# Down products and gated up rows inside the feed-forward iterations, and the fold in the experts' block

## Chip, cores and metric

The kernel runs on all eight cores of one Trainium2 chip. Every core gets the same program and the same inputs, turned so that its own two batches come first. The metric is the device time of the slowest core in microseconds (us). Three executions took 691.05, 691.91 and 693.23 us; the median is 691.91.

## The reference

x has 16 batches of 256 tokens of width 128. The output is x after two gated blocks, each with a layer norm modulated by vectors made from `c`:

```python
h = layernorm(x) * (1 + ca) + sa
x = x + ga * encoder(h)        # linear attention (16 heads, 64 features), then a feed-forward part
h = layernorm(x) * (1 + cb) + sb
x = x + gb * peer(h)           # product-key experts
```

- The encoder: q, k, v; features exp(projection - norm - max); kv sums; attention output; layer norm; `elu(out1 @ W1 + b1) @ W2 + b2` with 512 hidden units; layer norm.
- The experts: `q = h @ w_q` is normalised over ALL 4096 tokens (mean and variance of each of 2048 columns, gamma, beta), then compared with 32 keys in each of 8 heads and 2 halves. The 8 best sums of pairs choose 8 of 1024 experts per head. With `a_e = gelu(h . down_e)` the output is the sum over the chosen experts of softmax weight times `a_e` times `up_e`.

Because of the statistics over all tokens, every core carries all 16 batches through the encoder. It does the experts for its own two batches (four tiles of 128 tokens) only.

## The kernel before

Five phases follow each other, each in one block; at the end of a block all engines meet.

1. `setup` turns and multiplies weights.
2. `keys_phase` makes features of the keys for the 16 batches, and the sums. It also turns the modulation vectors into rows (`ROWS_KEYS`, `ROWS`) and stores them in the DRAM tensor `mod_rows`, whose rows are later loaded with a broadcast to all partitions.
3. `queries_phase` (L757) goes over 32 tiles n of 128 tokens. In iteration `it` TensorE (`body`, L1079) makes q and the scores of tile `it`, transposes the normalised features of tile `it - 3` and multiplies them with kv (the attention output, L1106). In the same block runs the feed-forward part, `ffn_programs` (L1112).
4. `fold_phase` (L1511) makes mean and variance of the 2048 columns from the covariance of h2, and folds the normalisation into the keys: `wkey` (128 x 512) and the offset row `bkey`.
5. `experts_phase` (L1689) goes over the four tiles: scores, top 8 by Max8 on VectorE, one-hot matrices, scatter matmuls on TensorE, a product with the activations, and the combining matmuls with `upg`, the gated up rows.

The order on each engine is the order of the program; engines meet only by semaphores. `two_sweeps` (L65) joins attention and feed-forward: iteration `it` of the attention is issued, and from `it = 32` on behind it feed-forward iteration `it - 32`:

```python
for it in range(start + BATCH + lag):
    if it < count:
        first(it, it % 2, it // 2)
    if it >= start:
        second(it - start)
```

VectorE has 38 attention iterations, TensorE 35, ScalarE 39 and GpSimd 37, so the last ones overlap the feed-forward part ("the overlap").

A feed-forward iteration i works on several batches. TensorE (`body`, L1441): first product (W1) of batch i-1, transpose of x1 of batch i (`turn_x1`, L1415), covariance of i-5 (L1427), second product (W2) of batch i-2 (L1402, which waits for hid), and the turned weights of `W_AT`. ScalarE: z of i-1, two forms of o1 of batch i, exp, residual. VectorE (L1249 on): statistics of the second product of i-3, `hidden` of i-2 (L1209), `modulate` of i-4 (h2, L1234 and L1238), the gated sum of i-3 (L1219, L1224), statistics of x. GpSimd (L1299 on): for batch i-3 the reciprocal root of the first variance (L1279, L1281), a difference for o1 (L1289), an addition of a row (L1297), the second root, then in iterations 4 to 13 an iota. There are 21 iterations, 0 to 20.

From feed-forward iteration 17 on (`EXPERTS`) TensorE also makes the down products of one own tile each (L1469, 8 experts blocks of 128) in the banks of the first product, and ScalarE puts Gelu on them (L1371). The last of the four is in iteration 20.

In the fold, VectorE scales the identity with the gate (L1634), TensorE multiplies it with ones (L1597) so that the gate stands in every partition, ScalarE keeps it, and GpSimd makes the gated up rows, batch 0 ahead of its powers, batch 1 behind them (L1561). The offset products for `bkey` (L1625) come behind all key products. In the experts VectorE begins with a memset of `wb` (L1770).

The attention's buffers hold: `qf` three slots of 4 KB per partition, `ksb` two; `o1s`, `o1T` and `act_e` lie where hT was.

## Time and profile before

| | |
|---|---|
| median of 3 runs | 691.91 us |
| the profiled execution, its own time | 691.53 us |
| its span, first to last instruction (core 1, the slowest) | 689.7 us |
| spans of all cores | 685.5 to 689.7 us |
| busy: TensorE matmul, VectorE, GpSimd, ScalarE | 584.7, 552.0, 467.4, 376.2 us |
| TensorE's granted clock, mean of core 1 | 0.900 of full speed |

Times in the rows below are counted from the start of the span. PE is TensorE's matmul, PEld its weight load, DVE VectorE, ACT ScalarE, POOL GpSimd. An idle time in brackets stands in front of the instruction, with what ended it. Tiles named `late_` and `w_` live in several phases; those of the feed-forward part are `ffn_`, and its products in PSUM carry the names of the attention's banks (`qry_`).

### The profile page before, as it was taken

How to read it: one execution, taken by the hardware profiler on the slowest of the kernel's cores; microseconds unless marked ns; L12 is line 12 of the kernel's file. 1: busy time of each engine (PE TensorE's matmuls, PEld its weight loads, DVE VectorE, ACT ScalarE, POOL GpSimd, SP SyncE). 2: the span in 40 equal slices, each digit the busy share in tenths (PEclk: the TensorE clock that was granted, in tenths of full speed). 3: DMA queues.
4: the chain of work that ended last, by engine and by line, in shares of the span. 5: the costliest groups of instructions: out<-in, count | busy, mean ns of one | idle time of the engine just before them, and what ended most of it. 6: DMA issues, size and time to landing. Idle time of an engine off the chain costs nothing. (4 is left out here: it accounts for less than half of the span.)

```text
span 689.7 us, 11941 instructions; the slowest of 8 cores (685.5 to 689.7 us)
## 1 busy us (share of the span) xinstructions
PE 584.7 (85%) x3672; PEld 460.6 (67%) x3672; DVE 552.0 (80%) x1545; ACT 376.2 (55%) x721; POOL 467.4 (68%) x554
## 2 busy tenths in 40 slices
PE   3779999999997699999999999978888867736566
PEld 3656666666664488887788778777777767234565
DVE  1467888888874899999999999956989957799954
ACT  2546757676763466766666666667766620212321
POOL 2357687777763578888888878845777635268780
PEclk8689999999999999999999999999999997555555
DMA  7400000000000110101100011600111100000000
GB/s 186 119 29 10 15 9 15 14 13 16 9 1 0 66 61 33 32 31 41 53 32 31 32 53 37 203 1 11 43 44 46 47 0 1 1 1 0 5 4 9
DMA packets 18431, 23.36 MB, mean 34 GB/s; under 512 B 2560, under 2 KB 13488, under 8 KB 18240
## 3 DMA queue, kind: packets, MB, share of 16 engines
q1 hardware_dynamic: 18368, 22.60, 11.4%
q8 instruction: 30, 0.49, 0.3%
q14 instruction: 33, 0.27, 0.2%
HBM read 22.21 MB, written 0.38 MB: 33 GB/s over the span
## 5 line engine op out<-in xcount | busy, mean ns | idle before, releaser
L944 POOL TENSOR_TENSOR qry_weigh<-qry_qf,qry_ksb 128x512 f32<-128x512 f32 x64 | 95.8, 1496 | 0.2 <-ACT qry_qf L994 0.2
L994 ACT ACTIVATE qry_qf<-qry_qf 128x512 f32<-128x512 f32 x64 | 40.5, 632 | 71.8 <-DVE qry_qf L870 71.1
L1106 PEld LDWEIGHTS qry_pO<-w_G,qry_qnT 128*128 128x128 f32 x512 | 62.1, 195 | 11.4 <-ACT qry_qnT L1022 9.8
L1106 PE MATMUL qry_pO<-w_G,qry_qnT 128*128 128x128 f32 x512 | 65.2, 281 | 4.3 <-ACT qry_qnT L1022 4.3
L948 POOL TENSOR_TENSOR qry_wsum<-qry_weigh 128x256 f32<-128x256 f32 x64 | 61.5, 960 | 5.0
L580 POOL TENSOR_TENSOR key_half<-key_sq 128x256 f32<-128x256 f32 x64 | 46.7, 730 | 26.6 <-ACT key_sq L707 26.6
L643 PE MATMUL key_pG<-key_arg,w_h 128*128 128x512 f32 x128 | 60.3, 593 | 2.3 <-ACT key_arg L713 2.3
L458 DVE TENSOR_REDUCE key_rmax<-key_pD 128x1 f32<-128x512 f32 x64 | 43.9, 686 | 18.6 <-PE key_pD L98 18.6
L882 DVE SCALAR_TENSOR_TENSOR qry_qn<-qry_qf,qry_den 128x1024 f32<-128x1024 f32 x32 | 50.7, 1585 | 1.3 <-DVE qry_den L879 0.2
L707 ACT ACTIVATE key_sq<-key_pK 128x512 f32<-128x512 f32 x64 | 37.9, 593 | 20.8 <-PE key_pK L98 17.4
L936 POOL TENSOR_TENSOR qry_shift<-qry_sq 128x256 f32<-128x256 f32 x32 | 23.6, 736 | 36.9 <-ACT qry_sq L984 29.6
L475 DVE TENSOR_TENSOR key_arg<-key_pD,key_diag 128x512 f32<-128x512 f32 x64 | 44.2, 691 | 2.2
L870 DVE TENSOR_TENSOR qry_qf<-qry_pD,qry_off 128x512 f32<-128x512 f32 x64 | 44.2, 691 | 2.2
L854 DVE TENSOR_REDUCE qry_shift<-qry_pD 128x8 f32<-128x512 f32 x64 | 43.1, 674 | 1.1 <-PE qry_pD L98 1.1
L592 POOL TENSOR_TENSOR key_kfs<-key_arg 128x512 f32<-128x512 f32 x32 | 40.4, 1283 | 5.2 <-ACT key_arg L713 5.2
L724 ACT ACTIVATE w_G<-key_pG 128x512 f32<-128x512 f32 x32 | 19.2, 599 | 41.4 <-PE key_pG L643 41.4
L713 ACT ACTIVATE key_arg<-key_arg,key_ncmax 128x1024 f32<-128x1024 f32 x32 | 36.6, 1147 | 9.4 <-DVE key_ncmax L511 9.2
L465 DVE TENSOR_REDUCE key_diag<-key_half 128x8 f32<-128x256 f32 x64 | 26.5, 414 | 15.8 <-POOL key_half L580 15.8
L866 DVE TENSOR_REDUCE qry_off<-qry_shift 128x8 f32<-128x264 f32 x64 | 35.5, 555 | 4.4 <-POOL qry_shift L936 1.4
L1330 ACT ACTIVATE late_z<-qry_pK,w_b1p 128x256 f32<-128x256 f32 x64 | 25.1, 477 | 24.2 <-PE qry_pK L98 24.2
L1065 PE MATMUL qry_pS<-w_Wvo,w_G 128*64 128x128 f32 x512 | 35.5, 282 | 2.8 <-ACT w_G L999 2.0
L96 PE MATMUL key_pK<-w_Wk_high,w_hT_high 128*128 128x512 f32 x64 | 34.5, 539 | 2.0 <-POOL w_hT_low L596 2.0
(311 smaller groups left out, 1806.4 us busy)
## 6 DMA issues: line engine op xcount, KB each, us to landing
qry_ksb<-ks_rows SPq DMA_DIRECT2D x16, 512.0 KB, 3.8
late_rows<-mod_rows SPq DMA_DIRECT2D x16, 256.0 KB, 3.3
w_x<-in_L_attn_x SPq DMA_DIRECT2D x4, 512.0 KB, 8.2
key_rows<-mod_rows SPq DMA_DIRECT2D x16, 128.0 KB, 2.9
late_wq<-in_L_ffn_w_q SPq DMA_DIRECT2D x1, 1024.0 KB, 13.2
w_G<-in_L_attn_Wk SPq DMA_DIRECT2D x1, 512.0 KB, 3.2
w_G<-in_L_attn_Wq SPq DMA_DIRECT2D x1, 512.0 KB, 6.8
w_G<-in_L_attn_Wv SPq DMA_DIRECT2D x1, 512.0 KB, 7.8
```

Source lines behind the costliest of these rows:

```text
L458: nc.vector.tensor_reduce(rmax[:, q, 2 * j + u:2 * j + u + 1], pD[u][:], AX.X, MAX).then_inc(dash_max, 1)
L475: nc.vector.tensor_tensor(arg[:, q, j, u * 512:(u + 1) * 512].rearrange("p (h m) -> p h m", m=M), pD[u][:].rearrange("p (h m) -> p h m", m ...
L580: nc.gpsimd.tensor_tensor(half[:, u, :, :], heads[:, :, 0:DH // 2], heads[:, :, DH // 2:DH], ADD).then_inc(sq_halved, 1)
L592: nc.gpsimd.tensor_tensor(kfs[:, cols], arg[:, q, 0, cols], arg[:, q, 1, cols], ADD).then_inc(kfs_ready, 1)
L643: last = nc.tensor.matmul(pG[u][:], h[:, b, j, :], arg[:, q, j, u * 512:(u + 1) * 512], start=(j == 0), stop=(j == JT - 1))
L854: nc.vector.tensor_reduce(shift[u][:, :, (DH // 2, DH)[u]], pD[u][:].rearrange("p (h m) -> p h m", m=M), AX.X, MAX).then_inc(dash_max, 1)
L870: nc.vector.tensor_tensor(heads, pD[u][:].rearrange("p (h m) -> p h m", m=M), bc(off[:, u, :], 2, M), SUB).then_inc(arg_ready, 1)
L882: nc.vector.scalar_tensor_tensor(qn[:, n % 2, :].rearrange("p (h m) -> p h m", m=M), qf[:, n % 3, :].rearrange("p (h m) -> p h m", m=M), E ...
L944: nc.gpsimd.tensor_tensor(weigh[:, cols], qf[:, n % 3, cols], ksb[:, b % 2, cols], MUL).then_inc(weighed, 1)
L948: nc.gpsimd.tensor_tensor(wsum[:, heads, 0:M // 2], parts[:, :, 0:M // 2], parts[:, :, M // 2:M], ADD).then_inc(w_halved, 1)
L994: nc.scalar.activation(part, part, ACT.Exp).then_inc(exp_ready, 1)
L1106: last = nc.tensor.matmul(pO[:, 0, 0:D], qnT[:, p, :], kv[:, b, p, :], start=(p == 0), stop=(p == PAIRS - 1))
```

## The change

- `two_sweeps` issues the feed-forward iteration ahead of the attention's on TensorE, ScalarE and GpSimd; on VectorE too, from the third joint iteration on. TensorE's attention output moves behind the next feed-forward iteration (36 iterations instead of 35). To make room, `o1s` goes to the third slot of `qf`, `o1T` and the gate rows to the first slot of `ksb`. The second product of batch 1 waits for the copies of all transposed features.
- The down products are made in feed-forward iterations 6 to 13, half a tile (four matmuls) each, ahead of the second product; ScalarE copies them. One Gelu over all four tiles follows in iteration 17.
- The gate becomes a seventh row of `mod_rows`, loaded by two DMAs; GpSimd makes the gated up rows in iterations 14 to 17, two pieces of 128x256 in each.
- One turned weight (k = 3) goes from iteration 1 to 2, k = 4 from 2 to 3, k = 6 from 3 to 4.
- The fold and the experts share one block; the first scores wait for `wkey`, their second matmul for `bkey`. Offset products are issued by group, one iteration behind the key products. The memset of `wb` goes into the experts' iteration 1.

```diff
-def two_sweeps(first, count, start, second, lag):
+def two_sweeps(first, count, start, second, lag, leads=0):
     for it in range(start + BATCH + lag):
+        if it >= max(start, leads):
+            second(it - start)
         if it < count:
             first(it, it % 2, it // 2)
-        if it >= start:
+        if start <= it < leads:
             second(it - start)
...
-            two_sweeps(body, TILES + 6, TILES, ffn_vector(dve), FFN_LAG)
+            two_sweeps(body, TILES + 6, TILES, ffn_vector(dve), FFN_LAG, leads=TILES + 2)
...
                 n = it - 3
+                if it > TILES:
+                    output(n - 1)
                 if inside(n, TILES):
                     pe.wait_ge(qn_ready, n + 1)
...
+                if it < TILES and inside(n, TILES):
+                    output(n)
...
-            two_sweeps(body, TILES + 3, TILES, ffn_tensor(pe), FFN_LAG)
+            two_sweeps(body, TILES + 4, TILES, ffn_tensor(pe), FFN_LAG)
...
-        W_AT = (0, 1, 1, 1, 2, 3, 3)
+        W_AT = (0, 1, 1, 2, 3, 3, 4)
...
-        EXPERTS = BATCH + FIRST
-        pG = pF.rearrange("p f s -> p (f s)").rearrange("p (e t) -> p e t", e=EB)
+        DOWN_FIRST, DOWN_PARTS, PART = 6, 2 * LOCAL_TILES, EB // 2
+        GATE_FIRST, GATE_EACH, GATE_PART = BATCH - 2, 2, 2
...
+                for k in range((it - GATE_FIRST) * GATE_EACH, (it - GATE_FIRST + 1) * GATE_EACH):
+                    if inside(k, LOCAL * EB // GATE_PART):
+                        if k == 0:
+                            pool.wait_ge(loaded, (1 + LOCAL) * 16)
+                        b, first = k // (EB // GATE_PART), k % (EB // GATE_PART) * GATE_PART
+                        nc.gpsimd.tensor_tensor(w["upg"][:, b, first:first + GATE_PART, :], w["up"][:, first:first + GATE_PART, :],
+                                                bc(w["gate_row"][:, b, :], 1, GATE_PART), MUL)
...
-                n = it - EXPERTS
-                if inside(n, LOCAL_TILES):
-                    act.wait_ge(g_ready, n + 1)
-                    A(w["act_e"][:, n, :, :], pG, ACT.Gelu_apprx_tanh).then_inc(gelu_ready, 1)
+                m = it - DOWN_FIRST
+                if inside(m, DOWN_PARTS):
+                    act.wait_ge(d_ready, m + 1)
+                    A(w["act_e"][:, m // 2, m % 2 * PART:(m % 2 + 1) * PART, :], pXf[:], ACT.Copy).then_inc(d_kept, 1)
+                if it == BATCH + FIRST:
+                    act.wait_ge(d_kept, DOWN_PARTS)
+                    A(w["act_e"][:], w["act_e"][:], ACT.Gelu_apprx_tanh)
...
+                if b == 1:
+                    pe.wait_ge(handed["qn_kept"], 2 * TILES)
...
+            def down_products(m):
+                if not inside(m, DOWN_PARTS):
+                    return
+                n = m // 2
+                if m == 0:
+                    pe.wait_ge(w_kept, NB)
+                pe.wait_ge(h2T_ready, n // JT + 1)
+                wait_free(pe, d_kept, m, depth=1)
+                for e in range(PART):
+                    last = nc.tensor.matmul(pXf[:, e, :], w["downT"][:, m % 2 * PART + e, :], w["h2T"][:, n // JT, n % JT * P:(n % JT + 1) * P],
+                                            start=True, stop=True)
+                last.then_inc(d_ready, 1)
...
                 covariance(it - COV)
+                down_products(it - DOWN_FIRST)
                 second(it - SECOND)
...
+            sp.wait_ge(handed["weighed"], 2 * TILES)
+            for b in range(LOCAL):
+                sp.dma_start(w["gate_row"][:, b, :], mod_rows[b:b + 1, 0:D].broadcast_to([P, D])).then_inc(loaded, 16)
...
-            pe.wait_ge(gate_made, LOCAL)
-            for b in range(LOCAL):
-                last = nc.tensor.matmul(pg[:, b, :], w["ones"][:], gate[:, b, :], start=True, stop=True)
-            last.then_inc(gate_spread, 1)
...
-            for it in range(G + 4):
+            for it in range(G + 5):
                 if inside(it, G):
                     columns(it)
                 if inside(it - 4, G):
                     last = keys(it - 4)
+                    if it - 4 == G - 1:
+                        last.then_inc(w_ready, 1)
+                if inside(it - 5, G):
+                    last = offsets(it - 5)
             last.then_inc(w_ready, 1)
-            pe.wait_ge(shift_ready, G)
-            for g in range(QB):
-                last = nc.tensor.matmul(pb[:, g, :], shift[:, g:g + 1], keysT[:, g % PH, :, g // PH], start=True, stop=True)
-            last.then_inc(w_ready, 1)
...
-            V.memset(wb[:], 0.0)
+            fold_vector(dve)
...
+                if it == 1:
+                    V.memset(wb[:], 0.0)
...
+                if n == 0:
+                    pe.wait_ge(wkey_kept, 1)
                 nc.tensor.matmul(sims, w["h2T"][:, n // JT, n % JT * P:(n % JT + 1) * P], w["wkey"][:], start=True, stop=False)
+                if n == 0:
+                    pe.wait_ge(bkey_kept, 1)
```

## Rows read from the trace of the kernel before

**Rows 1.** Stretch, length, busy us of PE, PEld, DVE, ACT, POOL; clock; DMA share, GB/s.

```profile
447.70:478.40 30.70, 24.56 (x192) 23.50 (x192) 17.73 (x47) 20.88 (x45) 14.77 (x21) 0.94 0.01 1
478.40:531.20 52.80, 42.46 (x347) 40.60 (x346) 47.56 (x162) 37.94 (x78) 39.56 (x63) 1.00 0.16 46
```

**Rows 2.** Timeline of the overlap: start us, us, engine, line, operation, count, idle before.

```profile
446.99 0.69 DVE L870 TENSOR_TENSOR qry_qf<-qry_pD,qry_off 128x512 f32<-128x512 f32 x1
449.47 3.38 PE L1106 MATMUL qry_pO<-w_G,qry_qnT 128*128 128x128 f32 x16 [1.80 <-ACT qry_qnT L1022]
452.64 0.63 PE L1415 MATMUL qry_pD<-w_ident,w_h 128*128 128x128 f32 x2
463.69 2.05 PE L1106 MATMUL qry_pO<-w_G,qry_qnT 128*128 128x128 f32 x16 [1.36 <-ACT qry_qnT L1022]
470.09 0.69 DVE L1264 COPY late_wqT<-qry_pS 128x512 f32<-128x512 f32 x1 [6.05 <-PE qry_pS L1458]
478.45 1.19 DVE L1209 SCALAR_TENSOR_TENSOR late_hid<-late_ez,late_z 128x1024 f32<-128x1024 f32 x1
```

**Rows 3.** Timeline of VectorE in feed-forward iterations 12 to 14.

```profile
528.03 0.61 DVE L1219 SCALAR_TENSOR_TENSOR late_yc<-qry_pE,ffn_mv,late_rows 128x128 f32<-128x128 f32 x2 [0.38 <-POOL ffn_rs L1281]
531.23 1.20 DVE L1209 SCALAR_TENSOR_TENSOR late_hid<-late_ez,late_z 128x1024 f32<-128x1024 f32 x1
536.57 1.20 DVE L1209 SCALAR_TENSOR_TENSOR late_hid<-late_ez,late_z 128x1024 f32<-128x1024 f32 x1
538.74 0.60 DVE L1219 SCALAR_TENSOR_TENSOR late_yc<-qry_pE,ffn_mv,late_rows 128x128 f32<-128x128 f32 x2
```

**Rows 4.** Timeline of GpSimd, in the overlap and in iterations 12 to 14.

```profile
447.56 0.72 POOL L948 TENSOR_TENSOR qry_wsum<-qry_weigh 128x256 f32<-128x256 f32 x1
449.79 1.59 POOL L948 TENSOR_TENSOR qry_wsum<-qry_weigh 128x256 f32<-128x256 f32 x1
525.80 1.05 POOL L1308 IOTA late_iotaE<- 128x1024 f16 x1
537.32 0.52 POOL L1279 TENSOR_SCALAR ffn_ve<-ffn_mv 128x2 f32<-128x2 f32 x1
```

**Rows 5.** Groups of instructions (count, busy us, mean ns) and waits (total us, times, longest).

```profile
L1469 PE MATMUL qry_pK<-late_h2T,late_downT 128*128 128x128 f32 x64 | 8.0, 278 | 2.3 <-ACT late_act_e L1371 2.3
...
PE qry_pD L1402 <- DVE late_hid L1209: 7.4, 7, 1.3
```

**Rows 6.** Timeline of the end of the feed-forward block.

```profile
562.58 0.61 DVE L1238 SCALAR_TENSOR_TENSOR late_h<-late_hc,ffn_rs,late_rows 128x128 f32<-128x128 f32 x2
563.91 0.61 PE L1427 MATMUL qry_pO<-late_h 128*128 128x129 f32 x4
564.56 0.29 DVE L1267 COPY w_cov<-qry_pO 128x129 f32<-128x129 f32 x1 [1.37 <-PE qry_pO L1427]
567.34 1.02 ACT L1371 ACTIVATE late_act_e<-qry_pK 128x1024 f32<-128x1024 f32 x1 [2.20 <-PE qry_pK L1469]
```

**Rows 7.** Timeline of the fold and of the first scores behind it.

```profile
570.60 1.22 PE L1597 MATMUL fold_pg<-fold_gate,w_ones 128*128 128x128 f32 x4
577.20 0.15 DVE L1659 TENSOR_TENSOR fold_scale<-fold_gT,fold_inv 128x3 f32<-128x3 f32 x1
582.35 2.29 DVE L1659 TENSOR_TENSOR fold_scale<-fold_gT,fold_inv 128x2 f32<-128x2 f32 x1
585.95 1.86 PE L1625 MATMUL fold_pb<-late_keysT,fold_shift 128*1 128x32 f32 x32
586.05 0.69 DVE L1686 COPY late_wkey<-fold_pw 128x512 f32<-128x512 f32 x1 [0.89 <-PE fold_pw L1614]
588.73 2.05 PE L2017 MATMUL exp_pS<-late_wkey,late_h2T 128*128 128x512 f32 x2 [0.92 <-PEq L1517]
```

**Rows 8.** Timeline of VectorE in the experts.

```profile
589.18 1.76 DVE L1770 MEMSET exp_wb<- 128x2048 uint32 x1 [2.44 <-PEq L1517]
604.84 2.03 DVE L1831 MAX8 exp_kept<-exp_keyv 128x8 uint32<-128x20 f32 x24 [1.50 <-POOL exp_keyv L1916]
```

More of the change, by code:

```diff
@@ L56 @@
 ROWS_KEYS = (SA, CA1)
+ROWS_ALL = (GB,) + ROWS_KEYS + ROWS
 def sweep(eng, n, lag, body):
@@ L781, in queries_phase @@
         qnT = t.sb("qnT", [P, PAIRS, P])
+        w["o1s"] = [nc.alloc_sbuf_tensor_at(f"late_o1s{k}", [P, 2, SEQ], F32R, offset=qf_at + (2 * HM + k * 2 * SEQ) * 4) for k in range(2)]
+        w["o1T"] = nc.alloc_sbuf_tensor_at("late_o1T", [P, SEQ], F32, offset=ksb_at)
+        w["gate_row"] = nc.alloc_sbuf_tensor_at("late_gate_row", [P, LOCAL, D], F32, offset=ksb_at + SEQ * 4)
         pKK = t.ps("pK", [P, 2, 512])
@@ L1459, in body @@
                     last.then_inc(w_turned, 1)
-                n = it - EXPERTS
-                if inside(n, LOCAL_TILES):
-                    pe.wait_ge(z_ready, BATCH * FC)
-                    if n == 0:
-                        pe.wait_ge(h2T_ready, LOCAL)
-                    wait_free(pe, gelu_ready, n, depth=1)
-                    for e in range(EB):
-                        last = nc.tensor.matmul(pG[:, e, :], w["downT"][:, e, :], w["h2T"][:, n // JT, n % JT * P:(n % JT + 1) * P], start=True, stop=True)
-                    last.then_inc(g_ready, 1)
             return body
@@ L1615, in keys, with offsets @@
                 return last
-            for it in range(G + 4):
+            def offsets(k):
+                pe.wait_ge(shift_ready, k + 1)
+                for g in range(QB)[span(k)]:
+                    last = nc.tensor.matmul(pb[:, g, :], shift[:, g:g + 1], keysT[:, g % PH, :, g // PH], start=True, stop=True)
+                return last
+            for it in range(G + 5):
                 if inside(it, G):
@@ L1632, in _ @@
             V.tensor_scalar(moment[:], w["cov"][:, 0:D], N, None, MUL).then_inc(moments, 1)
-            for b in range(LOCAL):
-                V.tensor_scalar(gate[:, b, :], ident[:], w["mod"][:, b, GB:GB + 1], None, MUL).then_inc(gate_made, 1)
             dve.wait_ge(m_turned, 1)
@@ L1724, in experts_phase @@
         pS = [t.ps(f"pS{i}", [P, QB, NK]) for i in range(2)]
+        with ExitStack() as ctx2:
+            t2 = Tools(nc, ctx2, "fold")
+            banks = ([t2.ps(f"pc{i}", [P, 3, D + 1]) for i in range(2)], t2.ps("pm", [P, 512]), t2.ps("pv", [P, 2, QB]),
+                     t2.ps("pw", [P, QB, NK]), t2.ps("pb", [1, QB, NK]))
         pT = t.ps("pT", [P, 4, P], F16)
```

86 lines of the change are left out of this document (35 added, 51 removed).

## The prediction

> **What bounds the kernel now.** I read the stages first (busy time of each engine by stretch), then the timeline around each edit, then waits and groups of instructions for the durations. The stage table [rows 1] has to be read by its holes. The drain of the attention (447.7 to 478.4 us) keeps VectorE busy for only 17.73 of 30.70 us. In the feed-forward iterations (478.4 to 531.2) VectorE works 47.56 of 52.80 us: it is the bound. Behind 553 the last iterations are a chain, and it ends the block; two short blocks follow. Their chains are read step by step in [rows 6, 7].
>
> In the timeline the ELU results (hid) of two neighbouring iterations start at 531.23 and 536.57, with no hole on VectorE between: 5.34 us of its own work [rows 3]. In the iteration before, which has an iota of 1.05 us on GpSimd, the period is 5.82 us (from 525.41), as VectorE waits 0.38 us for GpSimd's reciprocal root before the gated sum [rows 3, 4].
>
> **1. Overlap and order of issue.** The first feed-forward turn needs only the last shifted scores, made at 447.7, yet comes at 452.64, behind attention output 29 [rows 2]; VectorE later waits 6.05 us. Walking the new order from queue to queue with the durations of the same stretch: turn at 447.7, o1 kept by ScalarE at 448.2 to 449.9. Behind those three copies now sits the key total, so the normalising of tile 30 slips by 1.6 us, to 450.2. Output 29 runs 454.4 to 456.4 (2.05 us at full clock, as output 31 shows), tile 31 is normalised by 459.0, two weight copies of 0.69 follow, and hid 0 starts at 460.9, the second product of batch 0 is done at 464.3. Outputs 30 and 31 are still to come: output 30 until 466.8, transposes until 467.8, product 1 until 472.0, two copies until 474.4, output 31 until 475.1. Then hid 2 starts at 476.6 instead of 478.45 [rows 2]. The last weight copy (0.69) has moved into iteration 4, behind it. Net -1.2 us. From both sides: -3.5, if the outputs never stand in front of VectorE; +1.9 and more is the second rival. The new wait for all qnT copies is met by about 469 and TensorE gets there after 469: nothing; were it late, the transposes of tile 31 are what it would stand behind.
>
> **2. Down products inside the iterations.** 64 matmuls of 278 ns, overlapping, took about 2.0 us for 16, so the 8 records (four products in two passes) of half a tile are 1.0 us in each of eight iterations. TensorE waits for hid 7.4 us in 7 iterations of even batches, 1.05 each, and the new products stand just ahead of that wait [rows 5]. They fit, nearly exactly: 0. In the iota iterations the period is half a microsecond longer, so there is more room. Without the cover, 8 x 1.0 = 8 us is the other end; I take 0, for the hole is measured. ScalarE gains a copy of about 0.6 us behind its last step of an iteration, where it then waits for TensorE. The one Gelu over 4096 elements (four times 1.02 us plus the table load) lies at iteration 17, after about 549, while VectorE goes on until 563: free.
>
> **3. The tail.** Now the block ends with the fourth Gelu, 567.34 + 1.02 = 568.36 (the boundary behind it stays). VectorE's own chain is done much earlier: last h2 562.58 + 0.61 = 563.19; TensorE's covariance (0.61) could end at 563.9, were it not behind 16 down products; with the copy of 0.29 the block could end at 564.25. So -4.1 us [rows 6].
>
> **4. Gated up rows inside iterations 14 to 17.** Eight GpSimd products of 128x256, two per iteration, between GpSimd's second reciprocal root and the first of the next iteration. An operation of this size takes about 0.73, so a pair 1.5 us. What does it meet? GpSimd's tiny add at 537.32 took 0.52 instead of 0.22 us: it ended at 537.84, as the hid of 536.57 + 1.20 = 537.77 ended. And the 128x256 sum at 449.79 took 1.59 us behind a VectorE product of two operands; its kind takes 0.72 [rows 3, 4]. The pair would arrive at about 537.0, in the middle of hid, and start at 537.8. It ends at 539.3, the root (1.0) at 540.4, and the gated sum starts then instead of 538.74: +1.65 us. Three iterations have a hid behind the pair (15 to 17): +4.95. In iteration 18 there is none and the root follows at once: +1.35. Sum +6.3 us. The other end is the iota's price: 1.05 us cost 0.48, so 1.5 us cost about 0.93, times four: +3.7, or less, +2.0, if only its 0.48 is paid. I take +6.3, as the sum at 449.79 is the same kind of instruction and the iota reads nothing.
>
> The Trainium skill ("Advanced Engine Details and Errata", GPSIMD Details) says that GpSimd shares an SBUF read and a write interface with VectorE and conflicts with VectorE instructions that have two SBUF inputs. By that rule this move is dear, and the 6.3 above is what it gives; a reader who trusts the iotas instead gets 3.7 or less.
>
> **5. Fold.** The gate row no longer passes through TensorE: its 4 matmuls (from 570.60) stood between the mean product and the columns, and two VectorE scalings ahead of the mean row: -0.45. Beside the second gated-up product VectorE's tiny scale product of 582.35 takes 2.29 us, where one of three columns takes 0.15: -2.14. The wkey copy ends at 586.05 + 0.69 = 586.74; the scores start only at 588.73, behind 1.86 us of offset products, their copy and a block boundary. In one block they start at about 586.85: -1.9. The offsets of the last two groups (10 of 32 products, 0.6) and the copy (0.6) end at about 587.3, before the second score matmul, 2 us after the first. Sum -4.5 us [rows 7]. The gate rows come by two DMAs issued when weighing is done, 80 us before their first use.
>
> **6. The memset of wb** (1.76 us) was hidden while VectorE waited for scores. It goes behind the flags of tile 1, into a wait for GpSimd of 1.50 us: +0.3 [rows 8]. If it held up GpSimd's packing beside it, it would cost 1.5; GpSimd's rows show it held by other VectorE work, so this is the other end. The Trainium skill ("VectorE: DVE Perf Modes", Zero memsets can be issued as uint32) counts one cycle per element; 2048 at 0.96 GHz would be an estimated 2.1 us, and then this edit costs 0.6. The row's 1.76 is shorter, and the sum goes by it.
>
> A seventh row for the keys stage adds a transpose and a wider copy at its start: +0.1, from nothing to 0.3.
>
> **Sum** against the profiled execution (691.53 us, span 689.7): -1.2 + 0 - 4.1 + 6.3 - 4.5 + 0.3 + 0.1 = -3.1, so 688.4. The median of the runs is 0.4 higher, 691.91: **688.8 us**.
>
> **Rivals.**
> - *The gated pieces cost no more than the iotas.* Then +2.0 instead of +6.3: 684.5 us. For it: GpSimd idles over 1 us per iteration; against it: the two held rows.
> - *The attention outputs become the wait (slower).* Three of them now stand behind feed-forward work that waits for hid, and hid stands behind add and normalise, which wait for those outputs: a ring over TensorE and VectorE. At 450 to 453 output 29 took 3.38 us and not 2.05, in a stretch after TensorE had waited 1.80 [rows 2]; if each of three outputs pays 1.3 and VectorE loses another 1.3 per turn of the ring, the overlap costs +6.6 instead of -1.2: 696.6. It is slower than before once the overlap costs more than +1.9.
> - *Gains and costs cancel.* The down products overflow their 1.05 us hole by some 0.3 in eight iterations, +2.4: 691.2. For it: only 0.05 us of room; against: the period is longer in seven of the eight. That the edit doesn't do what it says would look the same: with Gelu late on ScalarE the tail stays, and +4.1 gives 692.9.
>
> **How the numbers follow.** Forecast 0.45, cheap pieces 0.20, cancelling 0.22, ring of outputs 0.13. A change under 0.3% (2.1 us) can't be told from none. Faster by more: most of the forecast's share (0.38) and the cheap pieces: 0.58. Same: the rest of the forecast and cancelling: 0.29. Slower: 0.13. The range takes in the cheap pieces with 0.5 of spread at 684.0 and the cancelling case at 692.9.
>
> **What would show it.** Pieces: the start of the gated sum after its scale root, and hid intervals of 5.34 against 7.0 in iterations 14 to 17. Overlap: the start of hid 2 and the idle time before the attention outputs. Down products: hid intervals in iterations 6 to 13 still 5.82. Tail: the block ends with the covariance copy. Fold: scores 15.3 us after its first instruction instead of 19.8, and no scale product over 0.3 us. The prediction fails if hid intervals grow in iterations 6 to 13, or if hid 2 comes later than before relative to the last shifted scores.

## The result, and the profile after

The changed kernel takes 690.81 us (median of 20 executions), beside 692.73 us for the kernel before in the same sessions (20 executions). The ratio is 0.9974, with a 95% interval of 0.9965 to 0.9983: 1.8 us less of 691.91 (1.2 to 2.4). The forecast was 3.1 us less. The measured median lies inside the stated range, but the gain is below the 2.1 us that the prediction took for the least that can be told from none: what came is what it called "same" (0.29), not "faster" (0.58). Some executions of either kernel are disturbed and take over 710 us; the ratio leaves them out.

The program ends with its slowest core, and the cores differ. The view of the cores, after (span from first to last instruction, mean granted clock of TensorE):

```profile
core 1: 689.1 us, clock 0.894
...
core 6: 684.3 us, clock 0.908
```

I therefore read each landmark on all eight cores. The reference point of each core is the end of its last shifted scores in the attention (447.68 us on core 1 before [rows 2], 449.59 after). The table is worked out from the timelines of VectorE, as means over the cores, in us. "hid 4" is the start of ELU result 4 behind that point. "Tail" runs from the start of hid 13 to the end of the covariance copy, "boundary" from there to the fold's first VectorE instruction, "fold" from there to the experts' first Max8, "experts" from the first Max8 on scores to the start of the last group of them.

```
                            ratio   hid 4   tail  boundary  fold  experts
before                        -     42.40  23.54    4.12   22.66   45.79
after                       0.9974  40.91  29.23    0.31   20.58   46.30
e1 pieces spread            0.9890  41.11  23.19    0.31   20.95   46.29
e2 no pieces                0.9905  40.83  23.08    0.60   21.15   46.30
e3 old order                1.0034  44.20  29.22    0.31   20.77   46.30
e4 pieces in the fold       0.9941  40.57  23.05    0.60   23.37   46.30
e5 fillers                  0.9962  40.52  28.72    0.87   19.14   46.29
e6 old order, old copies    1.0009  42.08  29.23    0.31   20.92   46.30
e7 spread, fold order       0.9875  40.81  23.03    0.31   20.11   45.78
e8 e7 with fillers          0.9851  40.53  22.37    0.87   18.63   45.78
e9 e8, copy moved           0.9876  42.16  22.38    0.87   18.67   45.79
e10 e8, offsets last        0.9845  40.71  22.37    0.87   18.23   45.78
e11 e8, 3 fold fillers      0.9867  41.01  22.38    0.87   18.98   45.79
e12 e10, 1 fold filler      0.9833  40.72  22.38    0.87   17.05   45.79
```

From before to after: overlap -1.49, tail +5.69, boundary -3.81, fold -2.08, experts +0.51. The stretch from hid 4 to hid 13 is 51.39 us before and 51.43 after. The sum is -1.14, and the time fell by 1.8. These means mix clocks. Before, the granted clock fell once within the tail on cores 2, 6 and 7, whose tail is 24.6 us; on the other five it is 22.9. At like clock the tail therefore grew by 6.3 us, not by 5.7.

**Overlap** (answers [rows 2]). Timeline of VectorE on core 1, after: the last shifted scores, then the starts of hid 2, of the last weight copy, and of hid 3 and hid 4.

```profile
448.90 0.69 DVE L879 TENSOR_TENSOR qry_qf<-qry_pD,qry_off 128x512 f32<-128x512 f32 x1
...
476.86 1.19 DVE L1224 SCALAR_TENSOR_TENSOR late_hid<-late_ez,late_z 128x1024 f32<-128x1024 f32 x1
482.24 0.66 DVE L1279 COPY late_wqT<-qry_pS 128x512 f32<-128x512 f32 x1
483.59 1.20 DVE L1224 SCALAR_TENSOR_TENSOR late_hid<-late_ez,late_z 128x1024 f32<-128x1024 f32 x1
...
490.12 1.20 DVE L1224 SCALAR_TENSOR_TENSOR late_hid<-late_ez,late_z 128x1024 f32<-128x1024 f32 x1
```

Hid 2 starts 27.27 us behind the scores, against 30.77 before. From hid 2 to hid 4 it is 13.26 us where it was 12.07: the copy of 0.66 and a longer interval give 1.2 us back.

**Iterations 14 to 18** (answer [rows 3, 4]). Timeline of VectorE and of GpSimd on core 1, after:

```profile
541.57 1.20 DVE L1224 SCALAR_TENSOR_TENSOR late_hid<-late_ez,late_z 128x1024 f32<-128x1024 f32 x1
542.69 1.56 DVE L1249 SCALAR_TENSOR_TENSOR late_hc<-w_x,ffn_mv,late_rows 128x128 f32<-128x128 f32 x2
545.38 0.61 DVE L1234 SCALAR_TENSOR_TENSOR late_yc<-qry_pD,ffn_mv,late_rows 128x128 f32<-128x128 f32 x2 [0.60 <-POOL ffn_rs L1296]
548.57 1.20 DVE L1224 SCALAR_TENSOR_TENSOR late_hid<-late_ez,late_z 128x1024 f32<-128x1024 f32 x1
...
555.26 1.20 DVE L1224 SCALAR_TENSOR_TENSOR late_hid<-late_ez,late_z 128x1024 f32<-128x1024 f32 x1
```

```profile
541.97 2.13 POOL L1335 TENSOR_TENSOR late_upg<-late_up,late_gate_row 128x256 f32<-128x256 f32 x2
544.16 0.22 POOL L1294 TENSOR_SCALAR ffn_ve<-ffn_mv 128x2 f32<-128x2 f32 x1
...
562.16 1.45 POOL L1335 TENSOR_TENSOR late_upg<-late_up,late_gate_row 128x256 f32<-128x256 f32 x2
```

The pair of pieces arrives beside hid and takes 2.13 us; where no hid is beside it, it takes 1.45. The two centrings hc behind hid take 1.56 us, where they otherwise take 0.61, and the gated sum waits for GpSimd's root. From hid 13 to hid 14 it is 7.00 us, from hid 14 to hid 15 6.69; before, these intervals were 5.34 and 5.05.

**The end of the block, and the clock** (answers [rows 6]). Stretches of 3 us on core 1, after; columns as in [rows 1], the third number from the end is the granted clock:

```profile
561.00:564.00 3.00, 0.00 (x0) 0.00 (x0) 2.49 (x10) 0.00 (x0) 2.59 (x6) 1.00 0.00 0
564.00:567.00 3.00, 1.23 (x4) 0.93 (x4) 2.15 (x10) 0.00 (x0) 0.85 (x1) 0.52 0.00 0
...
570.00:573.00 3.00, 1.94 (x8) 1.04 (x6) 0.88 (x5) 0.26 (x2) 0.00 (x0) 0.50 0.01 3
```

TensorE has nothing to do from 561 to 564, for the down products that stood there are done; then its clock is granted at half (0.50 is 1.2 GHz, 1.00 is 2.4). The fold starts so on all eight cores. Before, the clock fell within 1 us of its start on three (1, 3 and 6). On core 4 of the kernel before, in the same view, with the fold from 566.9 on:

```profile
567.00:570.00 3.00, 2.56 (x20) 2.20 (x20) 1.39 (x7) 0.64 (x3) 0.56 (x1) 1.00 0.01 3
```

**Fold** (answers [rows 7]). Timeline on core 1, after: VectorE's last scaled keys, copy of the folded keys and first Max8; then TensorE's last keys (L1624), offsets (L1630) and first scores.

```profile
584.26 0.23 DVE L1677 TENSOR_TENSOR fold_keysS<-late_keysT,fold_scale 128x64 f32<-128x64 f32 x1
...
586.68 0.69 DVE L1699 COPY late_wkey<-fold_pw 128x512 f32<-128x512 f32 x1 [1.93 <-PE fold_pw L1624]
591.54 1.57 DVE L1799 MAX8 exp_sv<-exp_pS 128x8 f32<-128x32 f32 x15 [4.17 <-PE exp_pS L2046]
```

```profile
584.15 1.09 PE L1624 MATMUL fold_pw<-fold_keysS,late_wqT 128*128 128x32 f32 x6
585.18 0.48 PE L1630 MATMUL fold_pb<-late_keysT,fold_shift 128*1 128x32 f32 x6
585.58 1.06 PE L1624 MATMUL fold_pw<-fold_keysS,late_wqT 128*128 128x32 f32 x4
586.58 0.69 PE L1630 MATMUL fold_pb<-late_keysT,fold_shift 128*1 128x32 f32 x10
587.43 2.08 PE L2043 MATMUL exp_pS<-late_wkey,late_h2T 128*128 128x512 f32 x2 [0.16 <-DVE late_wkey L1699]
```

The scale product of 2.29 us is gone. But the last scaled keys, made at 584.49, are used at 585.58: TensorE is still at the keys and offsets of earlier groups.

**Memset** (answers [rows 8]). VectorE on core 1, after. The packing behind it no longer waits, but the memset is longer than what it covers: the experts take 0.5 us more.

```profile
602.47 1.76 DVE L1894 MEMSET exp_wb<- 128x2048 uint32 x1 [0.38 <-issue]
604.15 1.96 DVE L1851 MAX8 exp_kept<-exp_keyv 128x8 uint32<-128x20 f32 x24
```

### The profile page after: what moved, and what is told of

The parts are those of the page before. It is cut to its first block and busy times, and to the rows that moved or that the text cites. A ratio compares the mean times of both kernels' runs of the same rounds, so it can differ in the third digit from the quotient of the medians.

```text
span 689.1 us, 11939 instructions; the slowest of 8 cores (684.3 to 689.1 us)
## 1 busy us (share of the span) xinstructions
PE 591.9 (86%) x3669; PEld 464.9 (67%) x3669; DVE 553.2 (80%) x1543; ACT 379.7 (55%) x725; POOL 470.5 (68%) x560
## 5 line engine op out<-in xcount | busy, mean ns | idle before, releaser
L646 PE MATMUL key_pG<-key_arg,w_h 128*128 128x512 f32 x128 | 61.8, 606 | 2.3 <-ACT key_arg L716 2.3
L1121 PE MATMUL qry_pO<-w_G,qry_qnT 128*128 128x128 f32 x512 | 63.6, 277 | 0.0
L1031 ACT ACTIVATE qry_qnT<-qry_pE 128x512 f32<-128x512 f32 x64 | 34.5, 596 | 5.0 <-PE qry_pE L1102 4.9
```

Of the source, the lines that this page charges most:

```text
L646: last = nc.tensor.matmul(pG[u][:], h[:, b, j, :], arg[:, q, j, u * 512:(u + 1) * 512], start=(j == 0), stop=(j == JT - 1))
L1121: last = nc.tensor.matmul(pO[:, 0, 0:D], qnT[:, p, :], kv[:, b, p, :], start=(p == 0), stop=(p == PAIRS - 1))
```

## Experiments

All are built on the changed kernel, and ratios are against the kernel before. The changed kernel itself stands at 0.9974.

### e1 and e2: what the pieces cost

e1 issues one piece in each of iterations 8 to 15, ahead of the second deviations:

```
-        GATE_FIRST, GATE_EACH, GATE_PART = BATCH - 2, 2, 2
+        GATE_FIRST, GATE_EACH, GATE_PART = 8, 1, 2
...
                 add_shift(it - SECOND)
+                for k in range((it - GATE_FIRST) * GATE_EACH, ...):   # the pieces, moved up
                 rsigma(2, it - GATED)
```

> The changed kernel, but its eight gated pieces are issued one per feed-forward iteration in iterations 8 to 15, between the shift's addition and the second deviations, where GpSimd stood idle for 1.14 us before the statistics came, instead of two per iteration behind the second deviations in 14 to 17. My theory (the pieces cost +6.3 us only because a pair of 2.1 to 2.3 us sits in front of the next iteration's deviations on GpSimd, a queue without slack): a single piece of 0.7 us fits into the gap, so 6.3 us less all but some port stall of VectorE, 5 to 6 us below the changed kernel's ratio of 0.9974, ratio 0.989 to 0.991. Rival (what costs is that GpSimd and VectorE hold each other up for the length of each other's operation, wherever the piece lies): eight pieces cost at least half as much, ratio 0.993 or more. The intervals between the clipped hidden values in iterations 8 to 15 tell: 5.8 us by the theory, 6.2 or more by the rival.

Measured: 0.989 (0.9875 to 0.9905), 5.8 us below the changed kernel. The tail is 23.19 us instead of 29.23, and hid 4 to hid 13 stays at 51.43. GpSimd on core 1 of e1, iteration 11:

```profile
520.37 0.84 POOL L1312 TENSOR_TENSOR w_x<-w_x,late_rows 128x256 f32<-128x256 f32 x1
521.17 0.79 POOL L1323 TENSOR_TENSOR late_upg<-late_up,late_gate_row 128x256 f32<-128x256 f32 x1
522.35 0.22 POOL L1294 TENSOR_SCALAR ffn_ve<-ffn_mv 128x2 f32<-128x2 f32 x1 [0.39 <-DVE ffn_mv L1216]
```

A piece takes 0.79 us where it meets no hid, and 0.39 of the former 1.14 us of idle time are left behind it. The same eight pieces that cost 6 us cost nothing here. The theory holds and the rival falls. Two of them lie in iterations 14 and 15, where the changed kernel has pairs, and hid 13 to hid 15 takes 10.4 us as it did before. What is not separated is the place in the queue from the number: no run has one piece in the old place, or two in the new.

e2 leaves the gated product out: the up rows are loaded ungated in its place.

```
-                sp.dma_start(w["gate_row"][:, b, :], mod_rows[b:b + 1, 0:D].broadcast_to([P, D]))
+                sp.dma_start(w["upg"][:, b], io["up"].rearrange("(g e) d -> e g d", e=P))
```

> The changed kernel without the gated pieces: the up rows are loaded ungated into their place by two transfers, and no gated product is computed. What stays is the order of the overlap, the down products in the iterations, the merged block and the offsets by group. My theory: this gives back the whole +6.3 us and the covariance's +0.6 us (TensorE keeps its clock longer), so 6 to 7 us below the changed kernel, ratio 0.987 to 0.989; the last iterations' intervals fall from 7.0 and 6.7 us to 5.1 to 5.8. Rival (the pieces cost little on the path, since something else, like the covariance and the low clock, lengthens the tail): 3 us or less, ratio 0.993 or more.

Measured: 0.9905 (0.989 to 0.9921), 4.8 us less, somewhat under the 6 to 7 expected, and not apart from e1. By the traces the tail is 6.15 us shorter (23.08 against 29.23), the boundary 0.29 longer and the fold 0.57 longer, as two of its cores (0 and 6) had the fold at 22.6 us, their clock coming back 2 us later than on the others. By the stages this is 5.4 us less. They do not explain the time alone: the slowest core of this profile is core 2, with a fold of 20.6. The pieces' price in the tail is 6.15 us. At full clock, from e5 to e8, it is 6.35 (28.72 and 22.37).

### e3 and e6: what the order is worth

e3 issues attention's step before the feed-forward's on every engine again, and puts the attention output back in its old place on TensorE (not shown below). e6 adds `W_AT = (0, 1, 1, 1, 2, 3, 3)`, the old iterations of the weight copies.

```
     for it in range(start + BATCH + lag):
-        if it >= max(start, leads):
-            second(it - start)
         if it < count:
             first(it, it % 2, it // 2)
-        if start <= it < leads:
+        if it >= start:
             second(it - start)
```

> The changed kernel with the order of the kernel before in the overlap: attention's step first, then the feed-forward step, on every engine, and the attention output's product back in its old place on TensorE. All else as changed. Theory from the traces (the new order brought hid of iteration 4 from 30.8 to 27.3 us behind the last scores and kept 2.3 us of it): 2.3 us slower than the changed kernel, ratio 1.0005 to 1.0015. My forecast before the result: 1.2 us slower. Rival (the order gives nothing, since the chain behind it is set by the ring of attention outputs, and the difference of the two traces is where the core's scores ended): no difference, ratio 0.9974.

> The kernel with the old order in the overlap (as in the run before of that order), and the weight copies of VectorE also in their old iterations (three in iteration 1, one in 2, two in 3, none in 4). Theory (the old order with the new places of the copies was 1.0 us later than the kernel before at hid 4 on undisturbed cores because a copy of 0.69 us moved behind the overlap's hole): 1.0 us below the run with the old order alone, so ratio 1.002, and hid 4 at 41.6 us behind the last scores on a core whose clock stays full. Rival (the copies lie free either way, and the wait of the attention's deviations behind the iota is what is late): no difference, ratio 1.0034.

Measured: e3 1.0034 (1.0022 to 1.0046), 4.2 us slower than the changed kernel, where I had expected 2.3; e6 1.0009 (0.9992 to 1.0026). Timelines of VectorE on core 1, whose clock stayed full in the overlap in both: hid 4 of e3 (last scores at 448.9), then of e6 (last scores at 446.2).

```profile
491.45 1.19 DVE L1220 SCALAR_TENSOR_TENSOR late_hid<-late_ez,late_z 128x1024 f32<-128x1024 f32 x1
```

```profile
487.75 1.20 DVE L1220 SCALAR_TENSOR_TENSOR late_hid<-late_ez,late_z 128x1024 f32<-128x1024 f32 x1
```

That is 42.6 and 41.6: the copies' new places cost 1.0 us under the old order, as the theory for e6 had it, and its rival falls. Most of the rest of e3's excess is the clock. Cores whose clock fell once within the first 18 us of the overlap have hid 4 some 1.3 to 1.6 us later (two cores of e3, where it fell twice, 2.8): seven of eight cores in e3, three in e6, five before, two after. This is why e3 missed: by the table its hid 4 is 3.3 us later than in the changed kernel on the mean, though 2.0 at full clock; the measured 4.2 has an uncertainty of about 1 us. At full clock the new order is worth 2.0 us with the new copies (42.55 against 40.52), and 1.1 against the kernel before (41.59), plus about 0.4 on the mean because fewer cores lose their clock. Fewer lose it in the other profiles too: 11 of 80 cores in the ten profiles that have the new order and the new places of the copies (the changed kernel, and all experiments but e3, e6 and e9), 8 of 16 with the old order and the old copies (before, e6).

One fall of the clock, in the same stretch behind the scores, on cores 0 and 2 of the changed kernel (hid 2 at 28.77 and 27.24):

```profile
458.00:461.00 3.00, 1.81 (x8) 1.62 (x9) 1.62 (x2) 2.24 (x4) 2.10 (x3) 0.74 0.00 0
...
460.00:463.00 3.00, 1.59 (x11) 1.40 (x12) 1.84 (x3) 2.46 (x5) 1.95 (x2) 1.00 0.00 0
```

The programs are the same, and TensorE has about as much to do. What decides which core falls is open.

### e4: the pieces back in the fold

The gated pieces leave the iterations and stand in the fold as two products of 128x1024.

```
         def gpsimd(pool):
+            gated_up(0)                    # 128x1024, as before
             for k in range(G):
                 ...
+            gated_up(1)
```

> The changed kernel with the gated up rows back in the fold, as two large operations of GpSimd, one ahead of the inverse deviations and one behind them, as in the kernel before; the gate rows still come by their transfer. Theory: the iterations give back 6.3 us and the covariance 0.6, the fold takes back its port stall (2.14 us in one profile of the kernel before, more or less of it hidden on other cores), so 4 to 5 us below the changed kernel, ratio 0.990 to 0.992. Rival (in the fold the operation is hidden but for a small part): as without pieces, ratio 0.987 to 0.989. Rival (it costs the fold as much as the iterations): 0.996 or more.

Measured: 0.9941 (0.9928 to 0.9954), only 2.3 us below the changed kernel: outside all three expectations. The tail is as short as without pieces (23.05), but the fold takes 23.37 us, 2.2 more than in e2, and by cores 23.15 to 23.57 against 20.6 for most of e2. GpSimd and VectorE on core 3 of e4:

```profile
561.14 2.34 POOL L1578 TENSOR_TENSOR late_upg<-late_up,late_gate_row 128x1024 f32<-128x1024 f32 x1 [3.37 <-POOLq L763]
```

```profile
561.23 2.33 DVE L1645 TENSOR_SCALAR fold_moment<-w_cov 128x128 f32<-128x128 f32 x1
...
575.73 2.29 DVE L1670 TENSOR_TENSOR fold_scale<-fold_gT,fold_inv 128x2 f32<-128x2 f32 x1
```

Both operations on GpSimd stop VectorE for their whole length, the first one too: nothing delays it any more until the gate row is made, so it meets the fold's first scaling (2.33 us instead of 0.22). The first of these two stalls did not stand in my expectation. Together they make the last scaled keys 3.8 us later than in e2 (17.34 and 13.49 us from the fold's start, on the mean of the cores), but the copy of the folded keys only 2.2 us: with VectorE late, it waits less for TensorE behind its last keys.

### e5: keeping the clock

```
+            BUSY = {16: 14, 18: 16, 19: 16, 20: 4}
...
                 down_products(it - DOWN_FIRST)
+                keep_busy(BUSY.get(it, 0))   # so many products of 128x128 nobody reads
                 second(it - SECOND)
```

> The changed kernel with products that nobody reads put into TensorE's idle stretches of the last iterations: 14 down products of 128x128 ahead of the wait for hid 14, 16 behind each of the covariances 13 and 14, 4 behind the last. Theory (the down products, gone from the block's end, had kept TensorE's granted clock at full for the fold on five of eight cores; now it is at 0.50 on all): the last covariance takes 0.61 us instead of 1.23, the fold from its first instruction to the first Max8 of the experts 19.4 us instead of 20.6; 1.7 us below the changed kernel, ratio 0.995. Rival (the clock falls whether TensorE is busy there or not, or the fillers stand in front of the products that count): ratio 0.9974 or more.

Measured: 0.9962 (0.9948 to 0.9977). The interval includes both expectations; the trace tells them apart. Stretches on core 2 of e5, around the start of the fold at 568.65:

```profile
561.00:564.00 3.00, 2.17 (x19) 2.17 (x20) 2.36 (x9) 0.00 (x0) 1.20 (x3) 1.00 0.00 0
...
570.00:573.00 3.00, 2.36 (x17) 2.05 (x18) 1.84 (x4) 0.35 (x2) 0.00 (x0) 1.00 0.00 0
```

The clock is full at the start of the fold on all eight cores (on cores 5 and 6 it falls 3.1 us in and comes back 3.4 us later), the fold takes 19.14 us instead of 20.58 (expected 19.4), and the tail is 0.51 shorter. The four products behind the last covariance cost 0.56 at the boundary, which I had not counted. So the low clock ahead of the fold and at its start costs 1.44 us of fold on the mean. It does not follow that every fall costs time: cores 5 and 6 have the shortest folds, 18.48 us. The stages that the fillers touch gain 1.39 us in all. The times of the two kernels, 0.9962 and 0.9974, are not apart by their intervals.

### e7 to e10: the fold's order, the memset, the copy

e7 is e1, with the memset behind the fold's last copy and the offsets of the last three groups behind the last keys. e8 adds fillers (`BUSY = {16: 8, 18: 8, 19: 14, 20: 4}`). e9 moves the weight copies of e8 to `W_AT = (0, 1, 1, 2, 2, 3, 3)`. e10 is e8 with all offsets behind the last keys:

```
-                if inside(it - 5, G):
-                    last = offsets(it - 5)
+            for k in range(G):
+                last = offsets(k)
             last.then_inc(w_ready, 1)
```

> The changed kernel with the gated pieces one per iteration (8 to 15), the clearing of the blocks' tile moved from iteration 1 of the experts to just behind the fold's last copy, where VectorE waits 4.2 us for the scores, and the offsets of the groups 3 to 5 all behind the last keys. Theory: the run with the pieces spread had 0.989; the clearing is worth 0.5 us (the experts' stage is 46.30 us now, 45.79 before) and the offsets 0.4 us: ratio 0.9877. Rival (both are hidden, as VectorE is not what sets the experts' second iteration and the last keys wait for their scaling): 0.989.

> As the run before (pieces spread, clearing early, offsets late) with products that nobody reads in TensorE's idle stretches: 8 ahead of hid 14, 8 behind covariance 13, 14 behind covariance 14, 4 behind the last. Theory: the clock stays full into the fold, another 1.7 us less, ratio 0.985. Rival (clock not held or fillers in the way): as the run before, 0.988.

> The combined kernel (pieces spread, clearing early, offsets 3 to 5 late, fillers) with one weight copy each taken from iteration 3 and 4 to 2 and 3. Theory (the copy of 0.69 us in iteration 4 lies on VectorE's own path, behind the hole of the overlap; in iteration 2 VectorE stands idle for 2.8 us): hid 4 at 39.8 instead of 40.52 us behind the last scores, ratio 0.984 against 0.985. Rival (the transposes on TensorE that feed it stand in front of attention output 30 or 31 and push hid 2): hid 2 later than 27.25 us, ratio 0.985 or more.

> The combined kernel with all sixteen offset products behind the last keys, as in the kernel before. It tells what the offsets by group are worth. My sum had -1.9 us for them with the merged block. Theory from the traces (16 offsets take 1.0 us at half clock, beside VectorE's copy of the folded keys, 0.69 us, and the keys come earlier by what is taken away from between them): no loss, from the first scaled keys to the first Max8 within 0.4 us of the combined kernel's 12.6 us, ratio 0.985. Rival (each offset at the end is on the path, as the sum had it): 1.5 us or more longer, ratio 0.987 or more.

Measured: e7 0.9875 (0.9855 to 0.9894), e8 0.9851 (0.9833 to 0.9869), e9 0.9876 (0.986 to 0.9891), e10 0.9845 (0.9831 to 0.9859). The intervals of neighbours overlap, so the steps are read in the table. In e7 the experts' stage is back at 45.8 us on all eight cores: the memset costs 0.5 where the change put it and nothing in the wait for the scores. VectorE on core 1 of e7:

```profile
575.82 1.76 DVE L1793 MEMSET exp_wb<- 128x2048 uint32 x1 [0.37 <-issue]
579.70 1.67 DVE L1802 MAX8 exp_sv<-exp_pS 128x8 f32<-128x32 f32 x16 [2.12 <-PE exp_pS L2047]
```

e10 shortens the fold by another 0.4 us against e8 (18.23 against 18.63, where single cores of e8 lie between 17.6 and 19.3), and by 0.9 against e5 (19.14), which has all offsets by group. Cores whose clock falls at like times, 10.8 us into the fold on core 2 of e5 (lines under step 5 below) and 10.6 us on core 4 of e10, show how. Core 4 of e10, whose fold starts at 562.33:

```profile
575.85 0.69 DVE L1709 COPY late_wkey<-fold_pw 128x512 f32<-128x512 f32 x1 [1.72 <-PE fold_pw L1634]
580.80 1.67 DVE L1810 MAX8 exp_sv<-exp_pS 128x8 f32<-128x32 f32 x16 [2.12 <-PE exp_pS L2055]
```

The copy comes at 13.52 us instead of 14.29, with no offsets between the last keys. The scores then start 0.99 us behind the copy, where the offsets stand in front of them, and not 0.16; but here the clock comes back to full at 17.4 us, during the scores, and the first Max8 is at 18.47 instead of 19.15. So offsets by group are not worth 1.5 us or more: with what the clock does, and with what else differs ahead of the fold between e5 and e10, they cost 0.9 against none by group. The last 0.4 of it (e8 to e10) is within the spread of the cores. e9 went the rival's way. Hid 2 comes at 28.75 instead of 27.25, on cores at full clock. TensorE on core 2 of e9 (last scores at 446.6) starts attention output 30 at 17.6 us behind them:

```profile
464.21 1.95 PE L1121 MATMUL qry_pO<-w_G,qry_qnT 128*128 128x128 f32 x16
```

In the changed kernel it starts at 16.2 (465.75 less 449.59): the transposes for the moved copy stand in front of it, the second group of them after a wait of 0.88 us for the copy of the first. VectorE's 2.8 us of idle time were no free place, since TensorE's queue was not free.

### e11 and e12: the clock inside the fold

e11 is e8 with three products per step of the fold ahead of the keys (steps 3 to 9); e12 is e10 with one (steps 5 to 9).

```
+                if 5 <= it < G + 4:
+                    nc.tensor.matmul(pm[:, 0:P], ident[:], wq[:, 0:P], start=True, stop=True)
                 if inside(it - 4, G):
                     last = keys(it - 4)
```

> The combined kernel with three products of 128x128 that nobody reads, in each of seven steps of the fold (from step 3), ahead of the keys' wait. Theory (the granted clock falls to 0.50 from about 10 us into the fold since the products there are short ones of 32 columns; a stream with full ones keeps it): the keys' last step and the scores run at full clock; two score products of 2.07 us at half clock become 1.04 each, so the first Max8 comes 2 us earlier, less the fillers' 0.5 us per step where TensorE is the bound: 0 to 2 us less, ratio 0.982 to 0.985. Rival (the clock falls all the same, and the fillers stand in front of the keys): 2 us or more longer, ratio 0.988.

> The kernel with all offsets last (and pieces spread, clearing early, fillers in the last iterations) plus one product of 128x128 that nobody reads, ahead of the keys in five steps of the fold (5 to 9), where the run with three each had kept the clock full but made the last keys 1.5 us later. Theory (one product per step is enough, and costs TensorE 5 x 0.17 us): from the folded keys' copy to the first Max8 3.0 us instead of 4.7, the last keys at most 0.8 us later, the fold 17.3 us on the mean of the cores instead of 18.2, ratio 0.983. Rival (one is too little: the clock falls as without, and the 0.8 us is lost): the fold 18.6 to 19 us, ratio 0.9855.

Measured: e11 0.9867 (0.9851 to 0.9883), e12 0.9833 (0.9808 to 0.9859). Stretches at the same place of the fold, first core 4 of e8 without these fillers, then core 0 of e12:

```profile
572.30:575.30 3.00, 3.00 (x25) 2.82 (x26) 0.90 (x2) 0.34 (x1) 0.00 (x0) 0.50 0.00 0
```

```profile
573.00:576.00 3.00, 3.00 (x47) 2.43 (x45) 1.72 (x5) 0.64 (x2) 0.00 (x0) 1.00 0.00 0
```

TensorE has 3.00 us of work in 3.00 in both, at half clock in one and full in the other. The first score product and the copy ahead of the first Max8, on core 0 of e12:

```profile
575.24 1.12 PE L2054 MATMUL exp_pS<-late_wkey,late_h2T 128*128 128x512 f32 x2
```

```profile
574.32 0.69 DVE L1711 COPY late_wkey<-fold_pw 128x512 f32<-128x512 f32 x1 [0.87 <-PE fold_pw L1634]
577.45 1.66 DVE L1812 MAX8 exp_sv<-exp_pS 128x8 f32<-128x32 f32 x16 [0.30 <-PE exp_pS L2057]
```

From the copy to the first Max8 it is now 3.1 us where e10 has 4.4 to 5.0. In e11 such a gain (2.96 instead of 4.82, on the mean) was eaten: the copy of the folded keys came 2.2 us later than in e8 (16.02 and 13.81 from the fold's start), as three products per step are more than the queue had room for, and its fold is 18.98 against 18.63. In e12 the fold is 15.8 to 16.7 us on six cores. On cores 2 and 4 the clock fell all the same, and it is 19.9 and 20.1. The time goes by the slowest core, hence the wide interval. The mean, 17.05, is near the 17.3 of the theory, but as a mixture: no core has 17.3, six are below it and two far above. In e10 the clock was low on all eight cores while the first scores began. e8, e10 and e12 beat the kernel before by 10 to 12 us and the changed one by 8.5 to 10; their intervals overlap one another, so what e12 adds is shown for its fold and not for its time.

## Why the prediction was right or wrong, step by step

**1. Overlap.** Forecast -1.2, measured -1.49 on the mean of the cores and -1.1 at like clock. That the number fits is in part luck. Hid 2 came 2.3 us earlier at like clock (27.25 against 29.52, 1.85 forecast), and the copy in iteration 4 and a longer interval took 1.2 back (0.69 forecast). On core 1 itself, which the working followed, the gain is 2.3: it is one of five on which the kernel before lost its clock early in the overlap. The walk put hid 2 at 28.9 us behind the scores (476.6 less 447.7), and it came at 27.3. The ring did not form. The direct test of the order (e3, e6) moved as forecast in sign, and more in size, for reasons of copies and clock.

**2. Down products.** Forecast 0, measured +0.04 over nine intervals. The hole of 1.05 us held them [rows 5]: between 490 and 540 us on core 1, TensorE's waits for hid before the second product (L1402, after L1429), nine in number, fall from 9.7 us to 2.8.

**3. Tail.** Forecast -4.1. The boundary fell by 3.81 with nothing else to end the block: the one Gelu is done at 554.9 us. Right, but this step took the down products away as if they did nothing else. They had kept TensorE's clock; without them the covariance takes 1.23 us instead of 0.61, a cost that no term had. The fillers of e5 give 0.51 of it back.

**4. Gated pieces.** Forecast +6.3, measured 6.15 (e2) by the tail and 6.35 at full clock. The parts fit too: the intervals hid 13 to 14 and hid 14 to 15 grew by 1.66 and 1.64 (1.65 each in the working). How it comes about was half seen: the piece does not wait until hid is over but drags with it (2.13 us a pair), and holds VectorE up too (hc 1.56 instead of 0.61). The Trainium skill ("Advanced Engine Details and Errata", GPSIMD Details) has GpSimd in conflict with VectorE instructions in a 2-port perf mode or with two SBUF inputs. The rows of hid and hc, which have two, agree; the scaling in e4 was held with one, and in which mode it ran no row shows. The rival that priced the pieces by the iota falls. The 4.8 to 5.8 us of e1 and e2 bear the price out.

**5. Fold: this is the step that failed.** Forecast -4.5, measured -2.08 on the mean. The working added three gains as if they were independent, and read them on core 1 alone. It put two terms at nothing without a reason: the wait for TensorE that VectorE meets once its own work is shorter, and the change of the clock at the start of the fold. At like clock, on core 0 before and core 2 of e5, read from the first VectorE instruction: last scaled keys 13.78 and 11.30, copy of the folded keys 15.16 and 14.29, first Max8 21.91 and 19.15. VectorE before and in e5:

```profile
580.61 0.23 DVE L1664 TENSOR_TENSOR fold_keysS<-late_keysT,fold_scale 128x64 f32<-128x64 f32 x1
581.99 0.69 DVE L1686 COPY late_wkey<-fold_pw 128x512 f32<-128x512 f32 x1 [0.89 <-PE fold_pw L1614]
588.74 1.37 DVE L1779 MAX8 exp_sv<-exp_pS 128x8 f32<-128x32 f32 x13 [1.86 <-PE exp_pS L2018]
```

```profile
579.95 0.23 DVE L1687 TENSOR_TENSOR fold_keysS<-late_keysT,fold_scale 128x64 f32<-128x64 f32 x1
582.94 0.69 DVE L1709 COPY late_wkey<-fold_pw 128x512 f32<-128x512 f32 x1 [2.50 <-PE fold_pw L1634]
587.80 1.66 DVE L1809 MAX8 exp_sv<-exp_pS 128x8 f32<-128x32 f32 x16 [4.17 <-PE exp_pS L2056]
```

- The gate's way through TensorE and the scale product held beside GpSimd: -0.45 and -2.14 forecast, -2.48 measured at the last scaled keys. Right.
- The last scores' start: -1.9 forecast, -1.89 measured from the copy to Max8 (6.75 and 4.86). Right in size, but it is the block boundary that gave it: e10, which has no boundary and all offsets behind the last keys, has 4.67 on the mean (4.95 on core 4). The offsets by group give nothing; the fold is 0.9 shorter without them (e5 to e10).
- Between the two, from scaled keys to copy: +1.6 (1.38 and 2.99), forecast nothing. VectorE now finishes sooner than TensorE can follow with keys and offsets, at a clock that falls there. A wait for TensorE has taken the place of part of the stall; e4 shows the same exchange the other way round.
- The clock at the start: +1.44 after against e5. On the mean before, with three low cores of eight, it was already some 0.75 (22.66 less 21.9). Net +0.7.

As measured, -2.48 - 1.89 + 1.61 + 0.7 is -2.1, the -2.08 of the table.

**6. Memset.** Forecast +0.3, measured +0.5 (46.30 against 45.79), and e7 takes it away again.

**7. Seventh row.** Not resolved: the last scores end at 446.5 us on the mean of the cores before and at 446.2 to 447.9 in the thirteen profiles with the seventh row, and single cores differ by up to 6 us within one profile.

The forecast sum was -3.1. With step 5 at -2.1 and the memset at 0.5 it becomes -0.5 and, with 1.49 for the overlap and the measured tail and boundary (+1.88 together, where steps 3 and 4 had +2.2; +2.5 at like clock), -1.1: the sum of the table. The rest, up to the measured -1.8 (1.2 to 2.4), stays open: the table holds the means of one execution, and the time is that of the slowest core. The "cancel" rival, at 691.2 us, came about as near to the result (691.91 less 1.8) as my forecast of 688.8, but neither of its mechanisms did: the down products do not overflow, and the Gelu is not late.

## What to carry to other kernels

Work moved into an idle engine is paid for where it lands in that engine's queue, and by what VectorE runs beside it: the same gated product cost 6 us as four pairs behind one instruction, 0 as eight single pieces in front of another, and 2.2 us in the fold. When a stall is removed, read the next engine's queue before the gain is added to others behind it; and when work of TensorE is taken from a stretch, ask what clock the next stretch will have. Where the slowest core sets the time, take durations from several cores, for one core's clock history can be worth as much as the change.

## What the runs showed of the hardware

- A GpSimd product of 128x1024 took 2.34 us and stopped for that time a VectorE scaling with one SBUF input (2.33 instead of 0.22 us) and a product of 128x2 (2.29 instead of 0.15). I had expected this of two-input instructions alone.
- Eight pieces of 128x256 take 0.79 us each (6.3 in sum) where two of 128x1024 take 4.7.
- TensorE was granted half clock in a stretch in which it was busy for all of its 3.00 us, and full clock in the same stretch of a kernel with five more products in the fold (e8, e12; e12 also has its offsets last). While the first scores began the clock was full on none of eight cores in e10, on six in e12 (five products) and on eight in e11 (21).
- Products that nobody reads shortened the fold: by 1.4 us when they stand ahead of it (e5), and on the mean by 1.2 inside it (e12 against e10). Neither shows in the kernel's time beyond the noise.
- In one execution the same program lost its clock in the overlap on two cores and not on six, at 1.5 us each time.
